# Softmax attention of a layered kernel: 50-row score stacks with two heads side by side, and a separate PSUM bank for the key and value projections

## What was changed

Queries and keys are split into two parts in a 4-byte format instead of three bf16 parts; a head's stack has three terms of 16 rows and two rows for the maximum, 50 in all. Two heads lie in one stack, at rows 0 and 64. Scores of two heads go to two neighbouring banks, and one activation reads both. The maximum products of four units of the following group are made in steps 23 to 25, the others in steps 0 to 17; the row of maxima is made at step 19 and sent to the stack by ScalarE's queue instead of SyncE's. The projections of keys and values get bank 4 to themselves and are spread over steps 14 to about 94 (half of the keys, values, the other half of the keys); the chain and the gated layer use bank 5 alone. The first batch's keys are stacked for the first two groups once their half has been projected.

```diff
-    PARTS = 3
-    TERMS = 6
-    STACK = TERMS * HD
+    PARTS = 2
+    STACK = 3 * HD
     DEEP = STACK + PARTS
+    SIDES, SIDE = 2, 64
+    CTX_EVEN = CTX + CTX % 2
...
-        bank = [psum(f"c_bank{n}") for n in range(8)]
-        k_dram = nc.dram_tensor("k_parts", (BATCH, PARTS, DIM, CTX), BF16, kind="Internal").ap()
-        q_dram = nc.dram_tensor("q_parts", (BATCH, PARTS, DIM, SEQ), BF16, kind="Internal").ap()
+        bank = [psum(f"c_bank{n}") for n in range(2)]
+        score_banks = psum("c_score", SIDES)
+        bank += [score_banks[:, n * 512:(n + 1) * 512] for n in range(SIDES)]
+        bank += [psum(f"c_bank{n}") for n in range(4, 8)]
...
+        k_stack = sb("k_stack", [P, 2, GROUP // SIDES, CTX_EVEN], F32R)
...
+        q_stack = sb("q_stack", [P, HEADS // SIDES, SEQ], F32R)
...
-        MAX_BY = 20
...
+        MAX_BY, MAX_FROM, EARLY = 18, 23, 4
...
+        KV_ORDER = [("k", u) for u in range(CHUNKS)] + [("v", b) for b in range(PAIRS)] + [("k", CHUNKS + u) for u in range(CHUNKS)]
+        KV_AT = [14 + 11 * n // 2 for n in range(len(KV_ORDER))]
+        GU_AT = [59 + 9 * p for p in range(IT // 2)]
+        FFN_AT = [86 + 2 * n for n in range(6)]
...
+        def early_maxes(g, t, ahead):
+            if (g >= GROUPS - 2 and not ahead) or t < MAX_FROM:
+                return range(0)
+            steps = STEPS - MAX_FROM
+            begun = [SIDES * (EARLY * n // (steps * SIDES)) for n in range(steps + 1)]
+            return range(begun[t - MAX_FROM], begun[t - MAX_FROM + 1])
+        def max_unit(u):
+            c, rest = divmod(u, 2 * GROUP)
+            pair, j, side = rest // 4, rest // 2 % 2, rest % 2
+            return c, pair, j, side
+        def side_rows(side, rows_):
+            return slice(SIDE * side, SIDE * side + rows_)
...
-            return bank[(2 if alone(i) else 4) + n % 2]
...
+        def alone_order(chain_at, kv_at):
+            chain, kv = [(s, 0, s) for s in range(52)], [(14 + 0.42 * (s - 14), 1, s) for s in range(14, 100)]
+            for _, kind, s in sorted(chain + kv):
+                (chain_at, kv_at)[kind](0, s)
+                yield kind, s
...
                 def stack_k(i, g, half):
                     c0, c1 = ((0, HALF), (HALF, CTX))[half]
-                    row = 0
-                    for part, times in ((0, 3), (1, 2), (2, 1)):
-                        src = k_dram[i, part, g * GROUP * HD:(g + 1) * GROUP * HD, c0:c1].rearrange("(h e) s -> e h s", e=HD)
-                        for r in range(times):
-                            sp.dma_start(k_stack[row:row + HD, g % 2, :, c0:c1], src).then_inc(k_stacked[g % 2][half].sem, 16)
-                            row += HD
+                    for term, part in enumerate((0, 0, 1)):
+                        src = k_dram[i, part, g * GROUP * HD:(g + 1) * GROUP * HD, c0:c1].rearrange("(q e n) s -> e n q s", e=SIDES, n=HD)
+                        for side in range(SIDES):
+                            row = SIDE * side + term * HD
+                            sp.dma_start(k_stack[row:row + HD, g % 2, :, c0:c1].bitcast(F32), src[side]).then_inc(k_stacked[g % 2][half].sem, 16)
...
-                def stack_max(i, g):
-                    sp.wait_ge(*max_row_ready(i, g + 1))
-                    for n in range(PARTS):
-                        sp.dma_start(q_stack[STACK + n:STACK + n + 1, g * GROUP:(g + 1) * GROUP, :],
-                                     max_row[n * GROUP:(n + 1) * GROUP, :]).then_inc(max_stacked.sem, 16)
...
+                def stack_max(i, g):
+                    act.wait_ge(*max_row_ready(i, g + 1))
+                    for n in range(PARTS):
+                        for side in range(SIDES):
+                            row = SIDE * side + STACK + n
+                            act.dma_start(q_stack[row:row + 1, g * 2:(g + 1) * 2, :].bitcast(F32),
+                                          max_row[side * 2:(side + 1) * 2, n, :].bitcast(F32)).then_inc(max_stacked.sem, 16)
...
+                def exponentials(i, g, t, first):
+                    n, b, pair = g * SCORES + t // SIDES, t // 4, t // 2 % 2
+                    act.wait_ge(*score_psum(i, n + 1))
+                    if not first or g * PAIRS + b >= 2:
+                        act.wait_ge(*tiles_added(i, g * PAIRS + b - 1))
+                    if t < STEPS - SIDES:
+                        act.activation(probs[:, (g * PAIRS + b) % 2, pair * 2:(pair + 1) * 2].rearrange("p h t s -> p (h t s)"),
+                                       score_banks[:], ACT.Exp).then_inc(prob_ready.sem, 1)
...
-                    step(dve.tensor_reduce(neg_max[:], chunk_max[:], AX.X, ALU.max, negate=True), 1)
-                    view = neg_max[:].rearrange("p (h j) -> p j h", j=TOK)
-                    step(dve.tensor_copy(max_part[:, :, 0, :], view), 2)
-                    step(dve.tensor_tensor(view, view, max_part[:, :, 0, :], ALU.subtract), 3)
-                    step(dve.tensor_copy(max_part[:, :, 1, :], view), 4)
-                    dve.tensor_tensor(max_part[:, :, 2, :], view, max_part[:, :, 1, :], ALU.subtract).then_inc(max_part_ready.sem, 1)
+                    dve.tensor_reduce(neg_max[:], chunk_max[:], AX.X, ALU.max, negate=True).then_inc(max_part_ready.sem, 1)
                 def max_row_copy(i, g):
                     dve.wait_ge(*max_row_psum(i, g + 1))
                     if g >= 1 or not isinstance(i, int) or i >= 1:
-                        dve.wait_ge(*max_stacked(i, 48 * g))
-                    dve.tensor_copy(max_row[:], rows_bank(g)[0:PARTS * GROUP, 0:SEQ]).then_inc(max_row_ready.sem, 1)
+                        dve.wait_ge(*max_stacked(i, 64 * g))
+                    dve.tensor_copy(max_row[:, 0, :], bank[0][0:GROUP, 0:SEQ]).then_inc(max_step.sem, 1)
+                    dve.wait_ge(*max_step(i, g + 1))
+                    dve.tensor_tensor(max_row[:, 1, :], bank[0][0:GROUP, 0:SEQ], max_row[:, 0, :].bitcast(F32),
+                                      ALU.subtract).then_inc(max_row_ready.sem, 1)
...
+                def wait_kv_bank(i, n):
+                    before = n - (2 if alone(i) else 1)
+                    if n == 0:
+                        pe.wait_ge(*ctx_in(i, 16))
+                        if not isinstance(i, int):
+                            pe.wait_ge(*x5_ready(i - 1, 0))
+                    if before >= 0:
+                        kind, u = KV_ORDER[before]
+                        pe.wait_ge(*(k_full_ready if kind == "k" else v_ready)(i, u + 1))
...
                 def max_scores(i, g, units, first=False):
                     for u in units:
-                        n, h, j, c = g * MAXES + u, u // 2 % GROUP, u % 2, u // (2 * GROUP)
+                        n, (c, pair, j, side) = g * MAXES + u, max_unit(u)
                         if u == 0:
                             pe.wait_ge(*q_stacked[g](i, 96))
+                            if not first:
+                                pe.wait_ge(*max_row_ready(i, g))
                         if u in (0, MAXES // 2):
                             pe.wait_ge(*k_stacked[g % 2][u * 2 // MAXES](i, 96 * (g // 2 + 1)))
-                        if n >= 3:
-                            pe.wait_ge(*max_read(i, n - 2))
-                        elif not first:
-                            pe.wait_ge(*max_read(i, min(n - 1, 0)))
-                        pe.matmul(bank[MAX_BANKS[n % 3]][:, 0:width(c)], q_stack[0:STACK, g * GROUP + h, j * P:(j + 1) * P],
-                                  k_stack[0:STACK, g % 2, h, c * CHUNK:c * CHUNK + width(c)], start=True,
+                        if side == 0 and n >= 2:
+                            pe.wait_ge(*max_read(i, n - 1))
+                        elif side == 0 and not first:
+                            pe.wait_ge(*max_read(i, 0))
+                        m = width(c) + width(c) % 2
+                        pe.matmul(bank[MAX_BANKS[n % 3]][:, 0:m], q_stack[side_rows(side, STACK), g * 2 + pair, j * P:(j + 1) * P],
+                                  k_stack[side_rows(side, STACK), g % 2, pair, c * CHUNK:c * CHUNK + m], start=True,
                                   stop=True).then_inc(max_psum.sem, 1)
                 def max_rows(i, g):
                     pe.wait_ge(*max_part_ready(i, g + 1))
                     for j in range(TOK):
-                        last = pe.matmul(rows_bank(g)[0:PARTS * GROUP, j * P:(j + 1) * P],
-                                         max_part[:, j].rearrange("p n h -> p (n h)"), ident_b[:], start=True, stop=True)
+                        last = pe.transpose(bank[0][0:GROUP, j * P:(j + 1) * P], neg_max[:, j * GROUP:(j + 1) * GROUP], ident[:])
                     last.then_inc(max_row_psum.sem, 1)
                 def scores(i, g, t, first):
-                    n = g * STEPS + t
+                    n = g * SCORES + t // SIDES
                     if t == 0:
-                        pe.wait_ge(*max_stacked(i, 48 * (g + 1)))
-                    if t == ROWS_STEP + 1:
```

(90 more changed lines are left out.)

442 lines of the change are left out of this document (200 added, 242 removed).

## The program it belongs to

```
x = x + _L1_xattn_ref(_layernorm(x, axis=-1), ctx_2048, ...)   # x: (4, 256, 256), ctx_2048: (4, 1601, 256)
...
Q = query @ Wq.T + bq
K = key_value @ Wk.T + bk
V = key_value @ Wv.T + bv
...                                                            # 16 heads of 16 channels
scores = jnp.einsum('bhsd,bhtd->bhst', Q, K) * scale
attn = jax.nn.softmax(scores, axis=-1)
ctx = jnp.einsum('bhst,bhtd->bhsd', attn, V)
return ctx @ Wo.T + bo
```

## The kernel as it stood

| | |
|---|---|
| time, median of 3 runs | 1394.37 us (1389.08 to 1396.7) |
| the profiled execution's own time, and its span | 1394.74 us, 1392.9 us |
| TensorE matmul / weight load busy | 1158.8 us (83%) / 748.5 us (54%) |
| VectorE / ScalarE / GpSimd busy | 817.0 us (59%) / 593.2 us (43%) / 267.3 us (19%) |
| last stage alone (first batch), 640 to 760 us: TensorE busy in slices of 40 us | 24.57, 19.57, 28.69 us |
| four passes, 760 to 1360 us: TensorE busy in slices of 40 us | 30.76 to 38.85 us |
| VectorE, ScalarE busy in 920 to 960 us | 32.62 us, 19.20 us |

### Its profile

The page is one execution under the profiler, slowest core; times in us unless marked ns, Lnnn a source line. Parts: engine busy times, 40 slices in busy tenths (PEclk is TensorE's granted clock), DMA queues, the critical chain, the costliest instruction groups (busy, mean ns, idle before and its releaser), DMA issues.

```text
span 1392.9 us, 20408 instructions
## 1 busy us (share of the span) xinstructions
PE 1158.8 (83%) x7136; PEld 748.5 (54%) x7136; DVE 817.0 (59%) x1724; ACT 593.2 (43%) x1123; POOL 267.3 (19%) x245
## 2 busy tenths in 40 slices
PE   3789898876989999995748779887998879988886
PEld 2355555543868888884423435353555436543355
DVE  2745545434567777775438746775665756666622
ACT  2232423222365555552412456544643546445630
POOL 3300000002445555532500022001300013000000
PEclk9899999975999999997867999999899999998998
DMA  9010100002111111101261233322232133223000
GB/s 311 2 48 1 48 1 1 1 0 69 46 46 46 46 46 46 39 27 62 71 104 51 36 87 85 89 37 54 83 55 82 37 65 87 43 82 51 15 8 8
DMA packets 63787, 73.71 MB, mean 53 GB/s; under 512 B 12265, under 2 KB 50346, under 8 KB 63682
## 3 DMA queue, kind: packets, MB, share of 16 engines
q1 hardware_dynamic: 60962, 68.09, 19.1%
q10 hardware_dynamic: 2720, 4.26, 0.9%
HBM read 59.69 MB, written 12.46 MB: 52 GB/s over the span
## 4 chain that ended last, share of the span: by engine, by line
PE 20%; DVE 12%; issue 12%; DMA 3%; SPq 3%; ACT 1%; POOL 1%; DVEq 0%; POOLq 0%; ACTq 0%
DVE chunk_max L1960 7%; PE c_bank L2234 3%; PE c_bank L2220 3%; PE c_bank L2045 3%; PE c_bank L2196 3%; PE c_bank L2128 2%; PE c_bank L2140 2%; PE c_bank L2178 1%; SPq L1563 1%; DMA q_stack<-max_row 1%; DMA q_parts<-q_part 1%; DVE c_den L1987 1%; PE c_bank L2151 1%; SPq L1580 1%; DMA c_ctxT<-in_ctxT 1%
## 5 line engine op out<-in xcount | busy, mean ns | idle before, releaser
L1790 ACT ACTIVATE probs<-c_bank 128x512 f32<-128x512 f32 x384 | 224.3, 599 | 298.4 <-PE c_bank L2220 295.5
L1960 DVE TENSOR_REDUCE chunk_max<-c_bank 128x1 f32<-128x512 f32 (+1 forms) x512 | 264.2, 567 | 148.3 <-PE c_bank L2196 146.6
L2196 PE MATMUL c_bank<-k_stack,q_stack 96*128 96x512 bf16 (+1 forms) x512 | 173.7, 366 | 43.4 <-DVE chunk_max L1960 23.0
L2220 PE MATMUL c_bank<-q_stack,k_stack 99*128 99x256 bf16 (+1 forms) x832 | 161.1, 285 | 33.3 <-DMA q_stack<-max_row 21.8
L2220 PEld LDWEIGHTS c_bank<-q_stack,k_stack 99*128 99x128 bf16 (+1 forms) x832 | 74.3, 102 | 122.0 <-issue 39.5
L2234 PE MATMUL c_bank<-probs,c_v 128*32 128x256 f32 (+1 forms) x1664 | 119.8, 404 | 3.2 <-ACT c_den L1779 1.8
L2196 PEld LDWEIGHTS c_bank<-k_stack,q_stack 96*128 96x128 bf16 x512 | 52.1, 103 | 116.0 <-DVE chunk_max L1960 76.2
L998 PE MATMUL b_bank<-lnT_hi,w_hi 128*128 128x512 f32 x256 | 105.0, 410 | 7.4 <-DVE h_full L1232 6.7
L999 PE MATMUL b_bank<-lnT_lo,w_hi 128*128 128x512 f32 x256 | 102.8, 402 | 0.0
L1000 PE MATMUL b_bank<-lnT_hi,w_lo 128*128 128x512 f32 x256 | 102.7, 401 | 0.0
L1049 POOL TENSOR_TENSOR h_lo<-h_full,h_hi 128x512 fp32r<-128x512 f32 x64 | 85.8, 1341 | 68.3 <-ACT h_hi L1096 68.3
(11 more groups left out here) (277 smaller groups left out, 2159.8 us busy)
## 6 DMA issues: line engine op xcount, KB each, us to landing
k_stack<-k_parts SPq DMA_DIRECT2D x96, 128.0 KB, 4.3
k_parts<-k_part SPq DMA_DIRECT2D x24, 384.0 KB, 3.0
c_ctxT<-in_ctxT SPq DMA_DIRECT2D x5, 1601.0 KB, 6.8
k_stack<-k_parts SPq DMA_DIRECT2D x96, 72.1 KB, 2.6
landing<-in_gateT SPq DMA_DIRECT2D x8, 512.0 KB, 3.8
landing<-in_upT SPq DMA_DIRECT2D x8, 512.0 KB, 4.7
landing<-in_downT SPq DMA_DIRECT2D x8, 512.0 KB, 5.7
a_ctxT<-in_ctxT SPq DMA_DIRECT2D x2, 1601.0 KB, 9.8
```

The costliest lines, as they stand in the source:

```text
L1790: act.activation(probs[:, (g * PAIRS + b) % 2, t % 4].rearrange("p t s -> p (t s)"), score_bank(g, t)[:], ACT.Exp).then_inc(prob_ready.sem, 1)
L1960: dve.tensor_reduce(chunk_max[:, u % (2 * GROUP), c:c + 1], bank[MAX_BANKS[n % 3]][:, 0:width(c)], AX.X, ALU.max).then_inc(max_read.sem, 1)
L2196: pe.matmul(bank[MAX_BANKS[n % 3]][:, 0:width(c)], q_stack[0:STACK, g * GROUP + h, j * P:(j + 1) * P], k_stack[0:STACK, g % 2, h, c * CHUN ...
L2220: last = pe.matmul(score_bank(g, t)[0:m, e * SEQ:(e + 1) * SEQ], k_stack[0:DEEP, g % 2, h, tile * P:tile * P + m], q_stack[0:DEEP, g * GRO ...
```

## Forecast, written ahead of the run

TensorE's own work, with its waits, was taken to set the end from 760 to 1360 us. Savings of 78 us, less perhaps 15 and 10 us of added waits, gave about 53 us net: 1341 us, range 1290 to 1388 us.

## On the chip

Slower: a run takes 4.9% more time than it did.

The kernel after the change takes 1466.08 us (median of 4 runs, 1458.53 to 1472.37) against 1395.53 us before: a ratio of 1.0486, 95% interval 1.0438 to 1.0535. It is slower by 70.6 us.

The account below looks back on a forecast made before the run.

Parts of the forecast that it names:

- Two heads may run side by side, 40 us for the maximum products and 10 us for the scores: TensorE's products of two heads overlap: 192 times 0.21 us, about 40 us saved on wide maximum products, 10 us on scores.
- The wait for the row of maxima should nearly go: TensorE's 18.3 us wait nearly vanishes, as rows are sent steps earlier by a queue with no key copies ahead.
- The wait for VectorE grows by perhaps 15 us: A pair of maximum products needs two of three banks free, so TensorE's 21.9 us wait grows by perhaps 15 us.
- The single score buffer adds perhaps 10 us: Scores have no second buffer and one exponential of 1,024 columns takes about 1.0 us, adding perhaps 10 us.
- I estimate 10 us: The first batch stacks its keys while it still projects, saving an estimated 10 us.
- The rival named: No overlap, 4-byte weight loads showing (40 us), score buffer costing 10 us, against 28 us saved: about 1416 us; slower given 0.10.

Follow-up runs that it names:

- the filler: The kernel after, with one more 4-byte TensorE product of 128 rows and 128 columns, read by nobody, in each of steps 6 to 25: 1513.94 us.

## Review

### Why the prediction was wrong

Forecast was 1341 us, 54 us faster; measured were 1466.08 us, 70.6 us slower.

**The main cause is TensorE's granted clock, which had no term in the sum.** Before, the score and maximum products filled 99 and 96 rows of the array; after, 50 and 48. The kernel after spends 385 us at 1.2 GHz, against 209 us before. Two pairs of runs show that shorter products bring this. When the kernel before had its products cut to 50 and 48 rows, it took 1517.27 us instead of 1395.35 and spent 509 us at 1.2 GHz. When the changed kernel, with the two heads' products one after the other, read 128 rows instead of 50 and 48, it fell from 1596.01 to 1434.75 us, and from 594 to 197 us at 1.2 GHz. With the heads side by side 64 rows could be read at most, and the step was small: 1450.98 us, and 354 us at 1.2 GHz. In both pairs the numbers that the value products read change as well; no run varies them alone. The price is the same in both: 122 us for 300 us more at 1.2 GHz, and 161 us for 397 us, 0.41 us for each. At that price the 176 us that the change adds (385 less 209) cost 72 us, an estimate from those runs.

The two profiled executions give the same without that price. From the start of the last stage at 640 us the kernel after takes 64 us longer (816.7 against 752.9 us). TensorE's busy time, weighted stretch by stretch with the granted clock (an estimate of what it would be at 2.4 GHz), fell from 564 to 522 us: 42 us of array time were saved. Its idle time grew from 142 to 176 us, 35 us lost to waits. What the busy time holds beyond the weighted one grew from 47 to 118 us: 71 us lost to the clock. (Sixteen value products take 1.8 times as long at 1.2 GHz, 1.93 against 1.07 us, and not twice; by that the clock cost 63 us and the array time saved is 34 us.)

How the clock is lost: most stretches at 1.2 GHz begin after TensorE has waited, before the change too, but with tall products they are short and with short ones they can last (and in the kernel before with half the rows at least two began with TensorE busy without a gap, for one of them through all of the 9.6 us ahead). The longest in the last stage's passes was 10 us before and 55 us after; it was 96 us in the kernel before with its products cut to 50 and 48 rows, of which TensorE was busy for 92.6 us, and 10 us in the changed kernel with 128 rows. How far the longer waits of the change add to this by beginning more stretches was not separated.

**"Two heads may run side by side, 40 us for the maximum products and 10 us for the scores": right that they overlap, and near in the total, but by other terms.** With both heads on the same rows, and so one after the other, two 512-column products take 0.72 us, side by side 0.50 us: 0.22 us, as forecast (0.21). But the same two products took 0.60 us before the change, in 2-byte data; in 4-byte data they are longer unless they overlap. So the gain is 0.10 us for each of 192 pairs, 19 us and not 40. Four score products went from 0.60 to 0.50 us as well, 0.10 us for each of 208 groups, 21 us and not 10. The 64 narrow pairs lost 0.07 us each (0.23 to 0.30 us). The Trainium skill, "TensorEngine Tiling (Array Packing)", section "Theoretical Speedup", gives up to 2x for products of at most 64 rows. The trace agrees that a pair overlaps (0.50 us against 0.72 us one after the other), at less than 2x. The page does not speak of the clock.

**"The wait for the row of maxima should nearly go": right, but not free.** It was 18.3 us, and after only one of 2.5 us is left, ahead of the passes. ScalarE, whose queue now sends the rows, spends 0.57 us on each of 64 sends, 36 us in all; from 760 to 1400 us these are 3.4% of the chain of work that ended last, about 22 us. The forecast had no term for that.

**"The wait for VectorE grows by perhaps 15 us": mis-sized.** It went from 21.9 to 58.0 us. The forecast had the cause: a pair needs two of three banks free. With the products handed out one at a time, the wait fell to 11.6 us and the time by 26 us.

**"The single score buffer adds perhaps 10 us": mis-sized.** TensorE's wait for the exponentials rose from 9.2 to 40.2 us. The exponential of 1,024 columns takes 1.025 us, as forecast, but the next scores wait for its end, and TensorE, which keeps its order, does not get to the work behind them. How much of the time this wait is worth, and how much of it comes of the sends that ScalarE now makes between exponentials, was not isolated. Alternating the two halves of the same two banks was not tried.

**"I estimate 10 us" for the first batch's earlier stacking: not seen.** The sums of the first group of the first pass are copied out at 790.0 us after and at 782.5 us before.

So apart from the clock the change comes out near even: 34 to 42 us of array time saved, 35 us lost to waits. The clock's 63 to 71 us are about the whole loss of 70.6 us.

The step of the argument that failed was to take the array time that shorter stacks free as time saved at an unchanged clock. The rival named, 4-byte products that show and no overlap, at 1416 us, missed it as well; its first half was right (0.72 us against 0.60 for two products one after the other), its second was not. Two explanations that I formed afterwards also fell as whole causes. That TensorE has become too idle does not explain how long the clock stays low: the kernel before with half the rows is busy 38.8 of 40 us in stretches granted 1.2 GHz throughout. And the waits alone do not: with the wait for VectorE cut from 58.0 to 11.6 us, the changed kernel still spends 365 us at 1.2 GHz, and with 128 rows it is back at the clock of before with nearly the same waits (83 us against 98).

### What to carry to other kernels

When a change shortens the stack of a product that fills much of TensorE's time, the granted clock belongs in the sum: read it by slices, and cut the rows alone in the old kernel (nothing else) before rebuilding a schedule around shorter products. Here each us that fell to 1.2 GHz cost about 0.41 us in the runs that kept TensorE busy, and the sum, 63 to 71 us, was more than the 34 to 42 us of array time that the change saved. When a change also widens the data format, time one product of the new format alone before counting what an overlap saves: here half of the 0.22 us that a pair gained only paid for the format. And in an engine that keeps its order, a wait for two buffers at once, or for the only one, holds up all the work behind it.

### What the runs showed of the hardware

- The number of rows that products fill moves the granted clock even when TensorE hardly rests: with 48 and 50 rows it was busy 38.8 of 40 us at 1.2 GHz throughout, with 96 and 99 rows 33.1 of 40 us at 2.4 GHz. A stretch at 1.2 GHz lasted up to 95.6 us with the short products and up to 10.2 us with the tall ones.
- Two halves side by side did not keep the clock as one tall product did: with 64 and 64 rows overlapped 354 us were spent at 1.2 GHz, with 128 rows one after the other 197 us. The runs do not separate how much of this is the shorter running time of overlapped products.
- Rows that mostly hold constants seem to count: reading 64 rows instead of 48 and 50 took the time at 1.2 GHz from 385 to 354 us and 15 us off the kernel, about 1%.
- Added work can cost less than it takes: the filler's 320 products, about 100 us at 2.4 GHz by estimate, cost 48 us; 52 us went into TensorE's idle time, and the time at 1.2 GHz fell by 49 us.
- A weight load of 4-byte data takes 0.19 us at 2.4 GHz against 0.10 us for 2-byte data, and 4-byte products one after the other take longer: four score products 0.73 us against 0.60 us for the 2-byte ones before. Side by side, two after two, four end in 0.50 us.
